# Transposing relative-position terms in fp32 before the split into bf16 parts, in place of after it

### What does this kernel compute?

```python
WS, NH, HD = 14, 12, 16
attn = jnp.einsum('bqd,bkd->bqk', q * scale, k)
Rh = rel_pos_h[_REL_IDX]          # (14, 14, 16)
Rw = rel_pos_w[_REL_IDX]
rq = q.reshape(-1, WS, WS, HD)
rel_h = jnp.einsum('bhwc,hkc->bhwk', rq, Rh)
rel_w = jnp.einsum('bhwc,wkc->bhwk', rq, Rw)
attn = attn.reshape(-1, WS, WS, WS, WS)
attn = attn + rel_h[..., None] + rel_w[:, :, :, None, :]
attn = jax.nn.softmax(attn.reshape(-1, WS * WS, WS * WS), axis=-1)
out = attn @ v
```

### What does the change do?

`rel` is transposed as it is, in fp32: nine transposes per image, one for each of three groups of heads and three tiles of tokens, where each takes 112 columns (28 rows by 4 heads, head = 3j + g) and fills one PSUM tile of 112x768. ScalarE rounds that tile to the first bf16 part, and VectorE makes the rest and the other two parts from it, now in stage `pad`. Since the partitions are then row and head, three DMAs on the SyncE queue bring the parts into the 28 rows each that `qr` wants. The stage `shift` does nothing any more; `rel_rows` takes one PSUM tile in place of three. The wait for the free ring place of `qr` moves from ScalarE to the SyncE queue, and TensorE waits at `top` for the three DMAs.

```diff
--- before.py
+++ after.py
@@ -170,7 +170,7 @@
     turn_of = [0, 0]
     uses = {}
     for stage, k, u, n in ORDER:
-        kinds = {"ln": "s", "qk": "b", "v": "b", "rel": "bb", "rel_rows": "bbb", "top": "b", "top_rows": "s",
+        kinds = {"ln": "s", "qk": "b", "v": "b", "rel": "bb", "rel_rows": "b", "top": "b", "top_rows": "s",
                  "mix": "s", "proj": "b", "fc1": "bb", "fc2": "b", "hid": "s", "adapt": "b", "dft": "b",
                  "mix1": "b", "mix2": "b", "idft": "b"}.get(stage, "")
         if stage == "attn":
@@ -213,7 +213,7 @@
         rstd = [sb(f"rstd{u}", [P, NT]) for u in range(B)]
         qk_rest = sb("qk_rest", [P, QKM, N])
         qk_part = [sb(f"qk_part{p}", [P, QKM, N], BF16) for p in range(PARTS)]
-        rel_part = sb("rel_part", [P, 3, PARTS, 2 * WS * NH], BF16)
+        qr_part = [sb(f"qr_part{p}", [P, NG * N], BF16) for p in range(PARTS)]
 
         qs_ring = [sb(f"qs{r}", [P, NH * N], BF16) for r in range(ATT_RING)]
         ks_ring = [sb(f"ks{r}", [P, NH, N], BF16) for r in range(ATT_RING)]
@@ -262,7 +262,7 @@
 
         at = PLACE_Q
         g_raw = part(P, at, NT, NPOS * NH)
-        rel_rest = part(P, at, 3, 2 * WS * NH)
+        rel_rest = part(P, at, NG * N)
         p_small = part(PAD_ROW + 1, at, NH, SMALL)
         o_tok = part(P, at + NH * SMALL, NT, C)
 
@@ -325,6 +325,7 @@
         rel_written = [sem(f"rel_written{u}") for u in range(B)]
         rel_loaded = [sem(f"rel_loaded{u}") for u in range(B)]
         rel_step = sem("rel_step")
+        qr_loaded = [sem(f"qr_loaded{u}") for u in range(B)]
         pad_step = [sem(f"pad_step{u}") for u in range(B)]
         fact_ready = [sem(f"fact_ready{u}") for u in range(B)]
         pad_ready = [sem(f"pad_ready{u}") for u in range(B)]
@@ -464,6 +465,13 @@
                             sp.dma_start(rel[u][p:p + rows_ * cols, tile_, axis * WS * NH:(axis + 1) * WS * NH], src)\
                               .then_inc(rel_loaded[u], 16)
                     sp.dma_start(pad_key[u], rel_scratch[u, WN:N, 2 * NM * NH:]).then_inc(rel_loaded[u], 16)
+                if stage == "rel_rows":
+                    nth = NTH[stage, k, u]
+                    if u >= REL_RING:
+                        sp.wait_ge(*filled(USES["attn", 0, u - REL_RING, LAST_LOGITS[0]][0]))
+                    for p in range(PARTS):
+                        sp.wait_ge(rel_step, nth * 3 + p + 1)
+                        sp.dma_start(qr[u][p * 2 * WS:(p + 1) * 2 * WS, :], qr_part[p][0:2 * WS * GH, :]).then_inc(qr_loaded[u], 16)
                 if (stage, k, u) == ("qk_load", 0, 1):
                     for segment in L2_SEGMENTS:
                         load(segment)
@@ -593,24 +601,22 @@
                                       rel_w_all[:, hf, :, :].rearrange("p n h -> p (n h)"), start=True, stop=True)
                         last.then_inc(full[uses[t][0]], 1)
                 if stage == "rel_rows":
-                    pe.wait_ge(const_loaded, 16)
-                    pe.wait_ge(rel_step, (NTH["shift", 0, u] + 1) * 4)
+                    pe.wait_ge(rel_loaded[u], 16 * (2 * len(REL_PIECES) + 1))
+                    for count in inputs(uses[0]):
+                        pe.wait_ge(*count)
                     for g in range(NG):
-                        for count in inputs(uses[g]):
-                            pe.wait_ge(*count)
-                        out = big16[0:REL_ROWS, uses[g][0], :]
-                        for j in range(GH):
-                            for t, lo, hi in ((0, 0, WH), (1, WH, WN), (2, WN, N)):
-                                terms = rel_part[0:hi - lo, t, :, :].rearrange("p a (r h) -> p a r h", h=NH)
-                                last = nc.tensor.transpose(out[:, j * N + lo:j * N + hi], terms[:, :, :, g * GH + j],
-                                                           identb[0:hi - lo, 0:hi - lo])
-                        last.then_inc(full[uses[g][0]], 1)
+                        for t, lo, hi in ((0, 0, WH), (1, WH, WN), (2, WN, N)):
+                            last = nc.tensor.transpose(tile(uses[0])[0:2 * WS * GH, g * N + lo:g * N + hi],
+                                                       rel[u][0:hi - lo, t, g::NG], ident[0:hi - lo, 0:hi - lo])
+                    last.then_inc(full[uses[0][0]], 1)
                 if stage == "top":
                     if n == 0:
                         pe.wait_ge(init_loaded, 16 * INIT_LOADS)
                         pe.wait_ge(qs_loaded[u], (k + 1) * (16 * (len(QRUNS) + len(KRUNS))))
-                    sources = USES["rel_rows", 0, u, 0][NG - 1:] if (k, n) == (0, 0) else []
-                    for count in inputs(uses[0], *sources):
+                    if (k, n) == (0, 0):
+                        pe.wait_ge(const_loaded, 16)
+                        pe.wait_ge(qr_loaded[u], 16 * PARTS)
+                    for count in inputs(uses[0]):
                         pe.wait_ge(*count)
                     if n == 2 * NG:
                         for h in range(NH):
@@ -793,12 +799,12 @@
                         act.wait_ge(*count)
                     act.dma_start(rel_scratch[u].rearrange("(t p) n -> p t n", p=P), g_raw[u]).then_inc(rel_written[u], 16)
                 if stage == "rel_rows":
-                    if u >= REL_RING:
-                        act.wait_ge(*filled(USES["attn", 0, u - REL_RING, LAST_LOGITS[0]][0]))
-                    for g in range(NG):
-                        act.wait_ge(*filled(uses[g]))
-                        nc.scalar.copy(qr[u][0:REL_ROWS, g * GH * N:(g + 1) * GH * N],
-                                       big16[0:REL_ROWS, uses[g][0], 0:GH * N]).then_inc(taken[uses[g][0]], 1)
+                    nth = NTH[stage, k, u]
+                    if nth:
+                        _, _, u2, _ = [step for step in ORDER if step[0] == stage][nth - 1]
+                        act.wait_ge(qr_loaded[u2], 16 * PARTS)
+                    act.wait_ge(*filled(uses[0]))
+                    nc.scalar.copy(qr_part[0][0:2 * WS * GH, :], tile(uses[0])[0:2 * WS * GH, 0:NG * N]).then_inc(rel_step, 1)
                 if stage == "pad":
                     act.wait_ge(pad_step[u], 3)
                     nc.scalar.activation(fact_exp[u][:, :, :], fact_exp[u][:, :, :], ACT.Exp).then_inc(fact_ready[u], 1)
@@ -951,24 +957,10 @@
                             v_small[u][0:SMALL, :, 0:HD], out[0:SMALL, 2 * N:2 * N + C].rearrange("p (h d) -> p h d", d=HD),
                             bias[0:SMALL, :].rearrange("p (h d) -> p h d", d=HD), ALU.add)
                     last.then_inc(taken[uses[0][0]], 1)
-                if stage == "shift":
-                    nth = NTH[stage, k, u]
+                if stage == "pad":
+
                     dve.wait_ge(setup_zero, 1)
                     dve.wait_ge(rel_loaded[u], 16 * (2 * len(REL_PIECES) + 1))
-                    if nth:
-                        _, _, u2, _ = [step for step in ORDER if step[0] == stage][nth - 1]
-                        dve.wait_ge(*filled(USES["rel_rows", k, u2, 0][NG - 1]))
-
-                    vec.tensor_copy(rel_part[0:WH, :, 0, :], rel[u][0:WH, :, :]).then_inc(rel_step, 1)
-                    dve.wait_ge(rel_step, nth * 4 + 1)
-                    vec.tensor_tensor(rel_rest[u][0:WH, :, :], rel[u][0:WH, :, :], rel_part[0:WH, :, 0, :], ALU.subtract).then_inc(rel_step, 1)
-                    dve.wait_ge(rel_step, nth * 4 + 2)
-                    vec.tensor_copy(rel_part[0:WH, :, 1, :], rel_rest[u][0:WH, :, :]).then_inc(rel_step, 1)
-                    dve.wait_ge(rel_step, nth * 4 + 3)
-                    vec.tensor_tensor(rel_part[0:WH, :, 2, :], rel_rest[u][0:WH, :, :], rel_part[0:WH, :, 1, :], ALU.subtract)\
-                       .then_inc(rel_step, 1)
-                if stage == "pad":
-
                     terms = rel[u][0:SMALL, 2, :].rearrange("p (a r h) -> p a r h", a=2, h=NH)
                     fact = [fact_exp[u][:, lo:hi, :] for lo, hi in FACTORS]
                     tops = [fact_top[u][:, i, :] for i in range(4)]
@@ -994,6 +986,16 @@
                     dve.wait_ge(pad_step[u], 5)
                     vec.tensor_scalar(pad_top[u][:, 1, :], pad_top[u][:, 1, :], pad_mask[:, WS:WS + 1], None, ALU.add)\
                        .then_inc(pad_step[u], 1)
+
+                    nth, use, span = NTH[stage, k, u], USES["rel_rows", 0, u, 0][0], slice(0, 2 * WS * GH)
+                    dve.wait_ge(rel_step, nth * 3 + 1)
+                    vec.tensor_tensor(rel_rest[u][span, :], tile(use)[span, 0:NG * N], qr_part[0][span, :], ALU.subtract)\
+                       .then_inc(taken[use[0]], 1)
+                    dve.wait_ge(*read(use))
+                    vec.tensor_copy(qr_part[1][span, :], rel_rest[u][span, :]).then_inc(rel_step, 1)
+                    dve.wait_ge(rel_step, nth * 3 + 2)
+                    vec.tensor_tensor(qr_part[2][span, :], rel_rest[u][span, :], qr_part[1][span, :], ALU.subtract)\
+                       .then_inc(rel_step, 1)
```

### Where does the old version spend its time?

How to read it: one execution, slowest core, us unless ns; L and a number is a source line. 1 busy time by engine, 2 the same in 40 slices (tenths; PEclk the granted TensorE clock), 3 DMA queues, 4 the chain that set the end, 5 groups by cost and what they waited for, 6 DMA issues and landing times.

```text
span 453.9 us, 6436 instructions
## 1 busy us (share of the span) xinstructions
PE 348.1 (77%) x2456; PEld 282.4 (62%) x2456; DVE 214.8 (47%) x491; ACT 151.6 (33%) x271; POOL 39.5 (9%) x83
## 2 busy tenths in 40 slices
PE   3730668585888889999996877067985599999997
PEld 2520346574867778878875566054654276888887
DVE  5400392490981872376563496055870362240034
ACT  2420123012322344344673124006473138325130
POOL 1100510000000030020301031000110000010000
PEclk9975676675995987999998699588999699999999
DMA  8512752642223200000031013521022000000001
GB/s 235 127 36 68 249 144 87 254 159 83 61 85 92 75 21 1 2 2 2 9 83 64 6 39 101 148 73 47 1 70 72 16 3 2 0 3 17 1 0 53
DMA packets 21439, 29.43 MB, mean 65 GB/s; under 512 B 2889, under 2 KB 17825, under 8 KB 21025
## 3 DMA queue, kind: packets, MB, share of 16 engines
q1 hardware_dynamic: 19649, 26.16, 19.2%
q10 hardware_dynamic: 1760, 2.86, 1.7%
HBM read 20.64 MB, written 8.21 MB: 64 GB/s over the span
## 4 chain that ended last, share of the span: by engine, by line
PE 51%; SPq 17%; DMA 15%; issue 7%; DVE 5%; ACT 3%; ACTq 1%; DVEq 0%
DMA ks<-qk_parts 9%; PE big L690 8%; PE big L700 5%; SPq L436 5%; PE one L540 5%; PE big L605 4%; SPq L464 4%; DMA area<-area 3%; SPq L417 3%; DVE top L1005 2%; PE big L755 2%; PE big L509 2%; SPq L487 2%; PE big L507 2%; PE big L679 2%
## 5 line engine op out<-in xcount | busy, mean ns | idle before, releaser
L1005 DVE TENSOR_REDUCE top<-big 98x4 f32<-98x784 f32 (+1 forms) x48 | 51.3, 1093 | 78.9 <-PE big L522 40.9
L826 ACT ACTIVATE probs<-big 98x784 f32<-98x784 f32 (+1 forms) x48 | 42.8, 921 | 47.8 <-PE big L510 35.8
L690 PE MATMUL big<-area,par 128*128 128x256 f32 x192 | 43.9, 387 | 0.7 <-DVE top L1005 0.6
L690 PEld LDWEIGHTS big<-area,par 128*128 128x128 f32 x192 | 36.6, 194 | 7.3 <-issue 2.5
L522 PE MATMUL big<-ks,qs 96*128 96x256 bf16 x96 | 16.5, 312 | 28.0 <-issue 14.7
L605 PE MATMUL big<-con,rel_part 98*84 98x98 bf16 x144 | 34.6, 347 | 2.5 <-DVE top L1005 1.5
L605 PEld LDWEIGHTS big<-con,rel_part 98*84 98x84 bf16 x144 | 28.2, 227 | 9.4 <-issue 3.4
L700 PE MATMUL big<-par,area 128*128 128x192 f32 x192 | 33.3, 331 | 0.0
L525 PE MATMUL big<-ks,qs 96*98 96x196 bf16 x96 | 22.5, 290 | 12.8 <-issue 7.3
L700 PEld LDWEIGHTS big<-par,area 128*128 128x128 f32 x192 | 31.9, 193 | 0.4
L1075 DVE TENSOR_TENSOR x<-big,x 128x384 f32<-128x384 f32 x20 | 11.1, 555 | 43.4 <-PE big L700 34.2
(11 more groups left out here) (132 smaller groups left out, 633.7 us busy)
## 6 DMA issues: line engine op xcount, KB each, us to landing
rel_scratch<-area ACTq DMA_DIRECT2D x4, 660.0 KB, 8.9
qk_parts<-qk_part SPq DMA_DIRECT2D x24, 96.0 KB, 1.9
qs<-qk_parts SPq DMA_DIRECT2D x8, 288.0 KB
ks<-qk_parts SPq DMA_DIRECT2D x8, 288.0 KB
qk_parts<-qk_part SPq DMA_DIRECT2D x24, 64.0 KB, 1.8
qs<-qk_parts SPq DMA_DIRECT2D x8, 192.0 KB
ks<-qk_parts SPq DMA_DIRECT2D x8, 192.0 KB
par<-packed SPq DMA_DIRECT2D x1, 1440.0 KB, 7.7
```

The lines of the kernel that those rows point to most:

```text
L690: last = mm(tile(use)[:, m % 4 * N:(m % 4 + 1) * N], w_fc1_all[k][:, kt, m * P:(m + 1) * P], xt_all[u][:, kt, :], start=kt == 0, stop=kt == 1)
L826: nc.scalar.activation(probs[nth % 2][0:rows, kt, :, 0:cols], tile(uses[0])[0:rows, :].rearrange("p (j n) -> p j n", j=GH)[:, :, 0:cols], ...
L1005: vec.tensor_reduce(top[u][0:rows, t, g * GH:(g + 1) * GH], out[0:rows, :].rearrange("p (j n) -> p j n", j=GH)[:, :, 0:cols], AX.X, ALU.ma ...
```

### What were the times without the change?

| | |
|---|---|
| median of 3 runs | 455.66 us (454.74 to 455.95) |
| span of the profiled execution | 453.9 us |
| PE busy | 348.1 us (77%) |
| PE weight loads (PEld) | 282.4 us (62%) |
| DVE busy | 214.8 us (47%) |
| ACT busy | 151.6 us (33%) |
| `rel_rows` transposes, L605, 144 of them | 34.6 us of PE |
| mean granted TensorE clock | 0.863 |
| chain that ended last | PE 51%, SPq 17%, DMA 15%, issue 7%, DVE 5% |

### What did the forecast say?

In the first attention block, a chain of waits through TensorE, the SyncE queue and the query and key loads was taken to bound the kernel. Terms 6.3 + 1 - 2 = 5.3 us less gave 450.5 us, range 445 to 457.

### Did it help?

The edit cost 1.4% of the run time.

The changed kernel takes 462.27 us (461.14 to 464.02) against 455.38 us for the kernel before on the same chip: a ratio of 1.0141, 95% interval 1.0103 to 1.0178. It is 1.4% slower. Ratios and intervals in this document are the recorded ones, from the fast runs of each pair of kernels, so they can differ from the quotient of the two medians by up to 0.3% (here the quotient is 1.0151).

A forecast was written before the change was run, and what follows sets the result against it.

The forecast's parts named there:

- The transposes: First attention block, TensorE: nine fp32 transposes per image take 1.4 us, 2.4 at the lower clock, about 6.3 us less.
- What the gain is worth: Shorter transposes on the chain: fourth image keeps all 6.3 us, third 1 us, first two gain nothing, already waiting.
- The round trip: Added between transposes and `qr`: a copy, three VectorE steps and three stores in the SyncE queue, some 5 us.
- The delay of the loads: SyncE queue waits some 6 us for the first image's parts; a draining full queue leaves 2 us delay for loads.
- The strongest way to the other side: The whole 6 us queue hold, and as much at the third image's stores, reach the end: about 460 us; slower 0.17.

### Why was the prediction wrong?

The main cause of the slower time is the data of the new stores. The relative terms now reach `qr` by three DMAs of 168 KB per image (the stores, one for each bf16 part), 2.06 MB in all. In the first block TensorE already waited for DMA: for the queries and keys, issued behind the shifted relative terms (`rel_load`, 11 DMAs) and the parameters. The stores' data delays these. With the stores left out (and zeros in place of the relative terms) the kernel took 451.27 us, 0.9849 of the kernel before; with them it takes 1.0141 of it. The difference, 2.9% or 13.3 us, is the price of the stores. With the stores cut to 32 bytes a row, and every wait for them kept, the ratio was 0.9946: so 2.0%, 8.9 us, is the price of their data (with whatever later landing it brings), and 1.0%, 4.4 us, that of issuing them and waiting for them. Without any wait of TensorE for the stores, whole ones still cost 1.5% more than those cut ones (1.0095 and 0.9946), so most of the 2.0% is not later landing.

**The transposes: right.** Nine fp32 transposes were put at 1.4 to 2.4 us in place of 8.56 and 8.25. They take 1.8 to 1.9 us. The lower bound was meant for the full clock, and at the full clock (granted clock 1.00) they take 1.8 us: one of them costs more than the layer norm's from which it was scaled. The upper bound doesn't come out of that scaling either; at half the clock 1.4 us would be 2.7.

**What the gain is worth: right in the sum, partly by luck.** 6.3 us for the fourth image and 1 us for the third were forecast, 7.3 in all. Without the stores the kernel gained 6.9 us, all of it behind the fourth image's burst of transposes: the burst starts at 171.28 us (170.96 before), and the MLP product behind it at 173.95 us in place of 181.07, 7.1 us earlier. The third image kept nothing of the forecast 1 us: its first maxima (the first matmul of `top`) came at 146.78 us, 144.57 before, behind a wait of 8.6 us. The queries and keys are the only recent DMA that this matmul waits for in that kernel, so it is probably their load; the profile names no releaser. What made up for it was not forecast: the MLP product behind the fourth burst ran 0.9 us shorter.

**The round trip: right in its steps, wrong as a whole.** It was put at some 5 us. Copy 0.80 us, VectorE 0.95, 0.56 and 0.96 us, and issues of about 3.4 us for three stores are near that. But the landing was left out: for the first image the copy starts at 66.91 us, the last store is issued by 71.13 us, and TensorE, which waits for it last, goes on at 87.69 us, 20.8 us after the copy began. Little of that is lost, as the kernel without stores comes to the same matmul at 84.53 us.

**The delay of the loads: this step failed.** The prediction gave the stores 2 us. It asked how long SyncE's queue is held for the parts, some 6 us, and how much of that a full queue would absorb. That question was answered well: with the stores cut to 32 bytes a row the queue was held for 6.6 us, but the load of shifted terms behind them took 10.95 us to issue in place of 16.65, and the parameters went out 0.9 us late. What it left out is that the stores carry data, which it put at nothing. With the whole stores the parameters went out at 87.43 us (82.77 before, 83.38 without stores), or 25.5 us after the first image's load of queries (21.4 and 20.9), and the first maxima of the first three images came 3.7, 9.0 and 12.6 us late. The term of 2 us measured 13.3: 8.9 for the data, and 4.4 for the hold and the waits, which alone is more than the 2 us.

**The strongest way to the other side** was given as about 460 us, by the hold of the queue passed on in full. The time came there (462.27 us), the mechanism didn't. Issued from ScalarE's queue, so that they held nothing in SyncE's, the stores cost about as much: 463.78 us, 1.0116 of the kernel before. The load of the next image's shifted terms then took 20.02 us to issue, and TensorE waited for keys at the first maxima of the first two images. Written to a buffer that nobody reads, with TensorE not waiting, they still gave 1.0095.

How the 8.9 us come about is known in part. Between 60 and 120 us six stores take 4.1 us of all 16 engines, while the second image's first maxima slip by 8.7 us against the kernel without stores and by 5.7 us against the one with 32-byte rows, counted from the same load. Nor are the engines full: while the load of shifted terms was being issued (71.17 to 86.91 us) their mean busy share was 0.27, and 0.34 in the kernel without stores. So the 16 engines as a whole are not full there; whether some of them are was not read. The shape has a share: the same bytes, written where nobody reads them, to 112 partitions instead of 28 gave 1.0002 in place of 1.0095, and half the bytes to 28 partitions gave 0.9999. Which part of the transfer the 28 rows slow wasn't found. One reading is at hand. The Trainium skill, "DMA: Bandwidth & Descriptors", in the section on why a DMA increments its semaphore by 16, says that a DMA issued by SyncE or ScalarE runs on the largest number of engines, at most 16, that divides the slowest dimension of both sides, and that each posts one increment. The packets agree: each whole store adds 126, which is 112 pieces and 14; each store to 112 partitions adds 128, which is 112 and 16; each one of 32-byte rows adds 42, which is 28 and 14. But by an estimate from that rule, 14 engines in place of 16 make a transfer longer by a seventh only, while the change of shape took away 0.9% of the 2.5% that unread stores cost (0.9849 to 1.0095), more than a third.

The gain of 6.9 us and the price of 13.3 add up to +6.4 us, as they must, being read from the same ratios. The timeline has 5.3 us at the fourth image's MLP product, and the profiled span 6.2 us at the end. One microsecond between the two is in the wait for keys of the second attention block (13.0 us before, 14.0 changed), which is as long without the stores (14.1 us).

### What carries over to other kernels?

Where a queue takes far longer to issue a load than the same load takes elsewhere (here 17.00 us against 8.0 for the ten DMAs of the first image's), DMA can be what the stretch waits for even if its engines look idle on average (0.27 to 0.34 here). In this case bytes added there delayed the loads behind them from either queue: 2.06 MB cost 2.0% of the time. Price a new DMA by its bytes and their shape in that stretch first, and by its issue and its wait second; a hold of such a queue was largely absorbed (the parameters went out 0.9 us late for 6.6 us of hold), though hold and waits together still cost 1.0%. And an on-chip rearrangement that an engine does on the way, as the transposes of the parts left `qr` with the right rows, has to be counted in when it is traded for fewer transposes.

### What did the runs show of the hardware that was not expected?

The bursts of bf16 transposes ran partly or mostly at the lower of the two clocks, the fp32 ones at the full one. The fourth image's burst, before and after, in the view by windows (us; busy of PE, PEld, DVE, ACT, POOL; granted clock; DMA share; GB/s):

```profile
171.00:179.30 8.30, 8.30 (x38) 6.92 (x36) 2.54 (x12) 2.84 (x3) 0.00 (x0) 0.80 0.00 0
```

```profile
183.70:185.50 1.80, 1.80 (x13) 1.32 (x10) 1.77 (x8) 0.82 (x1) 0.00 (x0) 1.00 0.00 0
```

The other three bursts of before stood at 0.61, 0.56 and 0.74, with TensorE busy for the whole of each; those of the changed kernel all at 1.00. 1.00 is 2.4 GHz, and a mean between 0.5 and 1.00 is a stretch that was partly at 1.2 GHz. The MLP product behind the fourth burst went from 6.22 us at a mean of 0.86 to 5.35 us at 1.00. So the fp32 bursts saved somewhat more than their number says, and the product behind them 0.9 us. Whether the long bursts themselves brought the clock down, or what stood before them, no run tells apart.
